# Graph attention on eight cores: a new order of the opening, and the first q/k stack's transfers issued by two engines

## What was changed

The order of several engines' lists in the opening is changed. SyncE fills the first stack before it loads the rest of the first sample's adjacency, the second sample's x and Wo (in that order). A fill goes head by head (three DMAs a head), with one semaphore a head, and the scores of the first row block wait for their own head alone. Of the first fill, SyncE issues heads 0 and 2, ScalarE heads 1 and 3. ScalarE rounds Wo in slot 9 instead of in the opening. VectorE's statistics and normalisations of the second sample's x move into slots 6 to 20; those of the first sample, and the rounding and splitting of hT and of the first weights, are interleaved anew. GpSimd splits Wk before it takes the second sample's inverse deviations, and Wo between the two pairs of them.

```diff
+NORM_PLAN = ((6, 14), (8, 16), (10, 18), (12, 20))
+ROUND_WO_AT = 9
...
-    STACK_DMAS = 3 * PER
+    STACK_ROWS = (slice(1, 3), slice(0, 3, 2), slice(1, 4, 2))
+    STACK_DMAS = len(STACK_ROWS)
...
-        stack_in = sem("stack_in")
+        stack_in = [sem(f"stack_in{j}") for j in range(PER)]
...
-                for row, parts in enumerate((slice(1, 3), slice(0, 3, 2), slice(1, 4, 2))):
-                    for j in range(PER):
+                for j in range(PER) if n else range(0, PER, 2):
+                    for row, parts in enumerate(STACK_ROWS):
                         sp.dma_start(f(qk_stack[n % 2][row * HD:(row + 1) * HD, :, j, :]),
-                                     f(qk_parts[j * HD:(j + 1) * HD, parts, :])).then_inc(stack_in, 16)
+                                     f(qk_parts[j * HD:(j + 1) * HD, parts, :])).then_inc(stack_in[j], 16)
...
             load_adj(0, 0)
-            load_vo("o", wo)
+            fill_stack(0, 0)
+            for nt in range(1, NT):
+                load_adj(0, nt)
 
             sp.wait_ge(hT_made, NT)
             for nt in range(NT):
                 load_x(1, nt)
-            fill_stack(0, 0)
-            for nt in range(1, NT):
-                load_adj(0, nt)
+            load_vo("o", wo)
...
-                if g % CU == 0:
-                    pe.wait_ge(stack_in, (n + 1) * STACK_DMAS * 16)
+                if nt == 0:
+
+                    pe.wait_ge(stack_in[j], (n + 1) * STACK_DMAS * 16)
...
-            for nt in range(NT - 1):
-                row_stats(0, nt)
+            row_stats(0, 0)
+            row_stats(0, 1)
             normalise(0, 0)
-            row_stats(0, NT - 1)
+            row_stats(0, 2)
+            normalise(0, 1)
+            row_stats(0, 3)
+            normalise(0, 2)
+            split_hT(0, 0)
+            normalise(0, 3)
             for nt in range(1, NT):
-                normalise(0, nt)
-            for nt in range(NT):
                 split_hT(0, nt)
             split_w("v")
             split_q(0, 0)
             split_k(0, 0)
-            for nt in range(NT):
-                row_stats(1, nt)
-            for nt in range(NT):
-                normalise(1, nt)
             for slot in range(SLOTS + CU + PER):
                 if slot < SLOTS:
                     add_adj_and_max(slot)
+                for nt in range(NT):
+                    if slot == NORM_PLAN[nt][0]:
+                        row_stats(1, nt)
+                    if slot == NORM_PLAN[nt][1]:
+                        normalise(1, nt)
...
+            def fill_first_stack(j):
+
+                act.wait_ge(q_lo_done, 1)
+                act.wait_ge(k_lo_done, 1)
+                for row, parts in enumerate(STACK_ROWS):
+                    nc.scalar.dma_start(f(qk_stack[0][row * HD:(row + 1) * HD, :, j, :]),
+                                        f(qk_parts[j * HD:(j + 1) * HD, parts, :])).then_inc(stack_in[j], 16)
...
+            for nt in range(3):
+                round_hT(0, nt)
             round_first_w("q")
             round_first_w("k")
-            for nt in range(NT):
-                round_hT(0, nt)
+            round_hT(0, 3)
             round_w("v")
             round_q(0, 0)
             round_k(0, 0)
             round_w("q")
+            fill_first_stack(1)
+            copy_v(0, 0)
             round_w("k")
-            copy_v(0, 0)
-            round_w("o")
+            fill_first_stack(3)
             copy_v(0, 1)
             copy_v(0, 2)
             copy_v(0, 3)
...
+                if slot == ROUND_WO_AT:
+                    round_w("o")
...
             split_w("q")
-            for half in range(2):
-                inverse_deviation(1, 2 * half, 2)
             split_w("k")
+            inverse_deviation(1, 0, 2)
             split_w("o")
+            inverse_deviation(1, 2, 2)
```

More of the change, by code:

```diff
@@ L746, in parts_free @@
                 if n:
-                    act.wait_ge(stack_in, n * STACK_DMAS * 16)
+                    for j in range(PER):
+                        act.wait_ge(stack_in[j], n * STACK_DMAS * 16)
             def round_q(s, c):
```

## The program it belongs to

```python
h = jnp.maximum(_layernorm(x, axis=-1), 0.0)        # x: (16, 512, 512), f32
q, k, v = (split_heads(h @ W.T) for W in (Wq, Wk, Wv))   # 16 heads of 32
a = jnp.einsum('bhnd,bhmd->bhnm', q, k) * 512 ** -0.5 + (adj + adj)[:, None]
row_nonzero = jnp.any(a != 0, axis=-1, keepdims=True)
a = jnp.where(row_nonzero, a, -jnp.inf)
p = jax.nn.softmax(a, axis=-1)
p = jnp.where(jnp.isnan(p), 0.0, p)
o = jnp.einsum('bhnm,bhmd->bhnd', p, v)
return x + merge_heads(o) @ Wo.T
```

## The kernel as it stood

| | before |
|---|---|
| time, median of three runs | 244.28 us |
| profiled execution, span of its slowest core | 244.8 us |
| TensorE matmul busy | 227.9 us (93%) |
| VectorE busy | 171.4 us (70%) |
| ScalarE busy | 165.4 us (68%) |
| GpSimd busy | 38.2 us (16%) |

### Its profile

How to read it: one execution, slowest core, us unless ns; L and a number is a source line. 1 busy time by engine, 2 the same in 40 slices (tenths; PEclk the granted TensorE clock), 3 DMA queues, 4 the chain that set the end, 5 groups by cost and what they waited for, 6 DMA issues and landing times.

```text
span 244.8 us, 4880 instructions; the slowest of 8 cores (237.2 to 244.8 us)
## 1 busy us (share of the span) xinstructions
PE 227.9 (93%) x1674; PEld 179.9 (74%) x1674; DVE 171.4 (70%) x426; ACT 165.4 (68%) x384; POOL 38.2 (16%) x42
## 2 busy tenths in 40 slices
PE   7589582999999999999999999999999999999995
PEld 7478462788787677777877877787777877678784
DVE  2572169695875995588878695878867569879543
ACT  2266400389987997576779768767668697879640
POOL 2535049200012001200120012001200120013000
PEclk9799977699999999999999999999999999999999
DMA  6998995046280064000039407801821077400013
GB/s 147 213 324 270 192 195 117 0 116 146 64 193 3 0 149 112 0 4 0 3 94 216 124 0 164 247 20 25 207 73 46 0 174 208 136 3 3 0 47 131
DMA packets 13321, 25.49 MB, mean 104 GB/s; under 512 B 2160, under 2 KB 2416, under 8 KB 13040
## 3 DMA queue, kind: packets, MB, share of 16 engines
q1 hardware_dynamic: 13296, 25.17, 41.4%
HBM read 10.49 MB, written 2.10 MB: 51 GB/s over the span
## 4 chain that ended last, share of the span: by engine, by line
PE 81%; DMA 8%; SPq 4%; ACT 3%; issue 1%; DVE 1%; DVEq 0%
PE t_ps L505 22%; PE proj_ps L394 21%; PE s_ps L497 13%; PE o_ps L534 12%; PE proj_ps L473 7%; DMA qk_stack<-qk_parts 5%; DMA pT<-in_wq 3%; SPq L332 3%; PE s_ps L473 2%; PE s_ps L394 1%; PE t_ps L515 1%; PE s_ps L412 1%; ACT pT L779 1%; ACT ring L766 1%; SPq L308 1%
## 5 line engine op out<-in xcount | busy, mean ns | idle before, releaser
L766 ACT ACTIVATE ring<-ring,neg_max 128x512 f32<-128x512 f32 x128 | 92.1, 720 | 33.2 <-DVE neg_max L623 32.9
L623 DVE CUSTOM_DVE_ANT_0 ring<-s_ps,adj_sb 128x512 f32<-128x512 f32 x128 | 85.2, 683 | 7.1 <-PE s_ps L497 7.0
L505 PE MATMUL t_ps<-ident,ring 128*128 128x128 f32 x512 | 76.8, 272 | 0.9 <-ACT pT L779 0.9
L505 PEld LDWEIGHTS t_ps<-ident,ring 128*128 128x128 f32 x512 | 62.8, 140 | 16.6 <-issue 1.6
L497 PE MATMUL s_ps<-qk_stack 96*128 96x512 f32 x128 | 61.4, 484 | 5.5 <-DMA qk_stack<-qk_parts 5.5
L636 DVE COPY pT<-t_ps 128x512 f32<-128x512 f32 x59 | 40.7, 690 | 29.4 <-PE t_ps L505 28.3
L779 ACT ACTIVATE pT<-t_ps 128x512 f32<-128x512 f32 x69 | 40.4, 587 | 8.5 <-PE t_ps L505 8.3
L497 PEld LDWEIGHTS s_ps<-qk_stack 96*128 96x128 f32 x128 | 24.6, 192 | 12.4 <-DMA qk_stack<-qk_parts 6.0
L869 POOL TENSOR_TENSOR r_row<-r_small 128x512 f32<-128x512 f32 (+2 forms) x10 | 8.7, 872 | 128.9 <-DVE r_small L653 128.9
L766 ACT ACTIVATION_READ_ACCUMULATOR ring<-ring,neg_max 128x1 f32 x128 | 24.4, 191 | 0.0
L581 DVE BATCH_NORM_STATS2 stats<-rows 128x6 f32<-128x512 f32 x8 | 5.6, 694 | 15.4 <-DMA rows<-in_x 15.4
(11 more groups left out here) (102 smaller groups left out, 304.3 us busy)
## 6 DMA issues: line engine op xcount, KB each, us to landing
qk_stack<-qk_parts SPq DMA_DIRECT2D x96, 128.0 KB, 2.3
rows<-in_x SPq DMA_DIRECT2D x8, 256.0 KB, 11.4
adj_sb<-in_adj SPq DMA_DIRECT2D x8, 256.0 KB, 8.0
v_first<-in_x SPq DMA_DIRECT2D x8, 256.0 KB, 3.3
out<-v_first SPq DMA_DIRECT2D x7, 256.0 KB, 2.1
pT<-in_wv SPq DMA_DIRECT2D x1, 1024.0 KB, 10.9
pT<-in_wo SPq DMA_DIRECT2D x1, 1024.0 KB, 19.2
pT<-in_wq SPq DMA_DIRECT2D x1, 768.0 KB, 12.6
```

What stands on the lines that cost most here:

```text
L505: mm = nc.tensor.transpose(t_bank("p", g)[:, m * P:(m + 1) * P], ring[:, g % RING, m * P:(m + 1) * P], ident[:, :])
L623: nc.vector.tensor_tensor_reduce(ring[:, g % RING, :], s_ps[:, g % (AHEAD + 1), :], adj_sb[:, nt, :], -2.0, 3e38, ALU.add, ALU.min, neg_ma ...
L766: nc.scalar.activation(ring[:, g % RING, :], ring[:, g % RING, :], ACT.Exp, bias=neg_max[:, g % UNITS:g % UNITS + 1], scale=-1.0, accum_ou ...
```

## Measured

Change in run time: -2.7%.

The changed kernel takes 237.54 us (median of four runs, 237.11 to 237.66), against 244.22 us for the kernel before in the same set: 6.7 us less. The ratio is 0.9725, 95% interval 0.9676 to 0.9773.

What follows compares the result with a forecast made beforehand. It took waiting, not work, to bound the opening: for v, for the first stack, then a slow ramp. About 10.5 us gained less 3.5 us given back made 244.3 - 7 = 237.3 us; it predicted 237.0 us, range 233.5 to 240.5.

Steps and rivals of the forecast that it cites:

- the stack's wait: TensorE's 5.53 us wait for the first q/k stack ahead of the slots; claimed to go, 5.5 us gained.
- the ramp behind it: Slow stretch after the stack's wait, at a granted clock of 0.63; claimed to fall from 8 us to about 6 us.
- brings TensorE to the slots 3 us earlier: Opening: 2.5 less 1.2 us from the wait for v, 1.3 from the clock, 0.3 from the order of rounding hT.
- a wait for v: TensorE's 2.47 us wait in the opening, behind ScalarE's rounding of Wo; about 1.2 us of it kept for ScalarE's issues.
- It gave back 3.5 us: In the slots: Wo's 1.91 us rounding on busy ScalarE and some 5.6 us of VectorE work, part hidden; 3.5 us lost.
- The feared collision of Wo's split with a normalisation: In the slots: Wo's 4.71 us split on GpSimd may again stretch a VectorE normalisation.
- the net gain of the profiled core: About 10.5 us gross less 3.5 us given back: 7 us off 244.3 us, giving 237.3 us.
- rounding hT earlier: Opening: the order of rounding hT brings TensorE to the slots 0.3 us earlier.
- SyncE's half of the issues: First stack fill: six issues on SyncE, about 4.4 us at 0.73 us each, ending near 25 us.
- The strongest way to the other side: Late second stack and Wo split: 12 us of stalls in the first twenty slots, 245.8 us; slower overall given 0.03.
- The order of the queue: Only the weights and one adjacency tile lie ahead of the first stack, so it should land by about 31 us.

## Review

### Why the prediction was right

**The main cause.** Two gates stood side by side ahead of the slots of the kernel before, and TensorE needed both open. One is the landing of the first q/k stack, whose twelve transfers lay in the queue behind the second sample's x and Wo, and for all of which the first score tile waited: TensorE stood 1.4 to 6.1 us for it, by core, and on seven of the eight cores then ran at a lowered clock (granted 0.63 for 8 us on the slowest). The other is VectorE, which normalised the second sample's x before its first eviction, and whose last two normalisations were held by two splits on GpSimd: 8.3 to 8.4 us for the pair, on every core. The change opens both gates, and no core then waits for the stack. The runs show that either alone gives nothing: the kernel before with GpSimd's splits moved out of the way took 244.05 us and with VectorE's work moved into the slots 244.1 us (both against 243.62 us); with the stack made ready head by head 244.46 us (against 244.27 us). And closing either in the changed kernel loses the whole gain: 244.64 us with the stack behind x and Wo again and one wait for all of it, and 246.94 us with VectorE's list put back (there VectorE waited for x, which now lies behind the stack, and no normalisation was stretched). So the 6.7 us need both. No run opens the two and nothing else on the kernel before; of the rest of the change, the place of Wo's rounding is worth under 1 us (237.95 us with Wo early) and the split of the issues nothing, and the new order of the first sample's own work was not undone alone.

Point by point:

- *The prediction said that the change removes the stack's wait (5.5 us), shortens the ramp behind it (2 us), and brings TensorE to the slots 3 us earlier, half of a wait for v among them: 10.5 us in all.* The mechanism was right, and each size a little low on the slowest cores. None of the stack's wait of 5.53 us was left. The ramp's same matmuls took 4.85 us in place of 7.55 us, at a granted clock of 1.00 in place of 0.62: 2.7 us. TensorE asked for its first score tile at 31.97 us in place of 35.61 us, 3.6 us earlier; the wait for v, of which 1.2 us had been kept, fell from 2.47 to 0.24 us. In all 11.9 us.
- *It gave back 3.5 us, for Wo's rounding on a full ScalarE and more work on VectorE.* The mechanism was right, the size too large: 2.4 us, of which 1.69 us is one wait of TensorE behind the rounding. The feared collision of Wo's split with a normalisation did not come: the split ended at 53.20 us, the normalisation that started at 52.87 us took 0.61 us, and none of the four took over 0.85 us on any core.
- *It took the net gain of the profiled core, 7 us, off the median time, 244.3 us.* That the result, 6.7 us, lies so near is luck: two errors cancel. The profiled core gained 9.5 us and not 7, but it was the late core of a late execution. Its span was 244.8 us, where the slowest core of the kernel before usually has about 242.3 us, so some 2.5 us of the 9.5 us are not in the median time. Its stack landed at 41.14 us, where on the other cores the first tile started at 34.4 to 38.1 us, and its wait for v of 2.47 us was 1.44 and 0.17 us on two other cores and absent on the rest. Over all eight cores the opening gained 7.2 us in the mean (1.2 us by reaching the first tile earlier, 4.0 us of waiting for the stack, 2.0 us on the ramp) and 5.3 us were left at the end. The number given, 237.0 us, is also 0.3 us under what its own terms add up to, 237.3 us, without a reason.
- *It gave 0.3 us to rounding hT earlier.* The two slowest cores show nothing of it: the first rounding of q comes at 18.21 us, against 18.16 us before. The other cores show more than 0.3 us. Over all eight, that rounding comes at 18.10 us in the mean in place of 18.71 us; over all cores of the eleven kernels traced here it is 17.7 us in the seven with the new order of the opening and 19.2 us in the four with the old. So this term was too small: 0.6 us by the two kernels, 1.5 us by all eleven. What it is worth in the kernel's time stays open, since no run undoes it alone.
- *It took SyncE's half of the issues at 0.73 us each, done near 25 us.* That step missed: 1.08 us each, done at 27.01 us, as ScalarE issued at the same time (with SyncE alone 0.64 us each). It cost nothing, since TensorE asked at 30.8 to 32.0 us, by core. With all twelve on SyncE the kernel took 237.04 us: the split of the issues is no part of the gain. The Trainium skill, "DMA: Bandwidth & Descriptors", section "Issuing engines are not separate DMA queues", states that several issuers at once save only the sequencer's time of issuing. The traces agree, and show that little even of that was saved: all twelve were out 6.5 us after the first with two issuers, 7.65 us with one.
- *The strongest way to the other side was a late second stack and a late split of Wo.* Neither showed: TensorE's longest wait in the first twenty slots is the 1.69 us.
- *The order of the queue.* The prediction treated it as what brings the stack in. By itself it is one of two ways to the same end: with the stack behind x and Wo again but waited for head by head the kernel took 239.38 us, so it is worth 2.3 us there; with one wait for all heads 7.3 us hang on it (244.64 against 237.32 us).

What stays open is how the gain divides between the idle time and the lowered clock after it. The slowest cores show 2.7 us on the ramp's matmuls, but no run changed one without the other.

### What to carry to other kernels

When two engines both stand ahead of the same start, list every gate with the time at which it opens, and judge a change by the last one that is left: here three single edits were each worth nothing, and the whole change, which opens both gates, is worth 2.7%. Moving a transfer forward moves another back, so look for who waits for that one (here VectorE for x, which turned the same new queue order into a loss of 2%). On several cores, read each wait on all of them before it goes into a sum: here the slowest core of one execution showed a gain of 9.5 us where the time fell by 6.7 us, and hid another term that the other cores showed.

### What the runs showed of the hardware

A VectorE operation of 0.54 us took 4.75 us beside a GpSimd operation of 4.71 us. The instructions of the normalisation's line in the kernel before (durations in ns, least, median, greatest), and the same line with GpSimd's splits moved ahead of them:

```profile
L588 DVE TENSOR_SCALAR rows<-rows,mean_var,rstd x8: 514/540/4748, 7.1 to 39.8; 128x512 f32<-128x512 f32 x8
```

```profile
L588 DVE TENSOR_SCALAR rows<-rows,mean_var,rstd x8: 514/542/547, 7.7 to 36.8; 128x512 f32<-128x512 f32 x8
```

The held ones and the splits beside them, in the kernel before:

```profile
36.16 3.41 POOL L854 TENSOR_TENSOR wk_lo<-pT,wk_hi 128x1536 fp32r<-128x1536 f32 x1
36.23 8.30 DVE L588 TENSOR_SCALAR rows<-rows,mean_var,rstd 128x512 f32<-128x512 f32 x2 [0.59 <-POOL rstd L844]
39.54 4.71 POOL L857 TENSOR_TENSOR wo_lo<-pT,wo_hi 128x2048 fp32r<-128x2048 f32 x1
```

Each held operation started just after a split (0.07 and 0.24 us) and ended about 0.3 us after it, at 39.86 and 44.53 us, where the splits ended at 39.57 and 44.25 us. The Trainium skill describes this in "SBUF — State Buffer", section "SBUF: two separate sides": VectorE and GpSimd share a port pair that one of them holds for a whole instruction while the other is blocked. The traces agree: the two took 3.63 and 4.75 us beside splits of 3.41 and 4.71 us, and with the splits moved away the longest took 0.547 us.

Two sequencers that issue at once slow each other: six issues in 6.48 us on SyncE beside three in 3.25 us on ScalarE, 1.08 us each on both, where SyncE alone took 0.64 us each for the same transfers (twelve in 7.65 us) and 0.73 us each in the kernel before (8.81 us). It is so on every core: the median issue of SyncE is 0.86 to 1.00 us beside ScalarE's and 0.59 to 0.60 us alone.
